# A decoder layer over 16 batches: step size jobs moved together, other work moved by one to three slots

## What was changed

The up job 3 goes ahead of the step size job 0, so that the four step size jobs stand together. One to three slots elsewhere go the squares, the readings of gate, in, proj and of the variance of the third norm, the silu of the skip gate, products of gate and up, one convolution, one product of step size and x, and in WKV the key differences (W_GAP), the products with v (W_EV) and the second step of the result (W_Y). No instruction is added or removed.

```diff
-        ("up", 1, 8, -2), ("proj", 0, 16, 1), ("up", 2, 8, -2), ("dl", 0, 2, 1), ("up", 3, 8, -2), ("dl", 1, 2, 1),
+        ("up", 1, 8, -2), ("proj", 0, 16, 1), ("up", 2, 8, -2), ("up", 3, 8, -2), ("dl", 0, 2, 1), ("dl", 1, 2, 1),
...
-A_SQ_1 = END["var23", 0] - SLOTS + 4
-A_SQ_2 = END["mean2", 0] + 6
+A_SQ_1 = END["var23", 0] - SLOTS + 3
+A_SQ_2 = END["mean2", 0] + 5
...
-A_VAR = {"var": END["var", 0] + 6, "var2": END["var2", 0] + 4, "var3": END["var3", 0] + 4}
+A_VAR = {"var": END["var", 0] + 6, "var2": END["var2", 0] + 4, "var3": END["var3", 0] + 6}
...
-A_IN = tuple(END["in", p] + (6, 5, 5, 5)[p] for p in range(4))
-A_GATE = tuple(END["gate", p] + (5, 5, 5, 5, 5, 6)[p] for p in range(6))
-A_PROJ = END["proj", 0] + 4
+A_IN = tuple(END["in", p] + (6, 5, 5, 6)[p] for p in range(4))
+A_GATE = tuple(END["gate", p] + (8, 6, 5, 5, 5, 5)[p] for p in range(6))
+A_PROJ = END["proj", 0] + 3
...
-SILU_G = END["sk", 3] + 4
+SILU_G = END["sk", 3] + 6
...
-D_UP = tuple(max(END["up", p] + 3, SILU_F + p) + (0, -1, 0, -1, 0, 0)[p] for p in range(6))
+D_UP = tuple(max(END["up", p] + 3, SILU_F + p) + (0, -1, -1, -2, 0, 0)[p] for p in range(6))
...
-G_CONV = tuple(END["in", p] + (8, 8, 9, 10)[p] for p in range(4))
-G_DX = tuple(SOFT + 2 * q + (3, 6, 5, 6)[q] for q in range(QN))
+G_CONV = tuple(END["in", p] + (10, 8, 9, 10)[p] for p in range(4))
+G_DX = tuple(SOFT + 2 * q + (3, 6, 4, 6)[q] for q in range(QN))
...
-W_Y = (18, 22)
+W_Y = (18, 20)
...
-W_GAP = 5
-W_EV = 11
+W_GAP = 3
+W_EV = 9
```

## The computation

```python
def _forward(resid, ...):                       # a state space block, E = 1024, N = 16, R = 128, K = 4
    rn = resid * rsqrt(mean(resid * resid) + EPS) * norm_w
    skip = rn @ skip_w.T                        # jobs "sk"
    x_in = rn @ in_w.T                          # jobs "in"
    conv = conv_b + sum(xp[:, k:k + L, :] * conv_w[:, k] for k in range(K))
    x = silu(conv)
    delta = softplus(x @ wd1.T @ wd2.T + wd2_b) # jobs "proj" and "dl" (the step size)
    A = -exp(A_log); Bm = x @ wB.T; Cm = x @ wC.T
    def step(h, inp):
        h = exp(d_l[:, :, None] * A) * h + (d_l * x_l)[:, :, None] * b_l[:, None, :]
        return (h, einsum('ben,bn->be', h, c_l))
    y = (scan of step + x * W_D) * silu(skip)
    return resid + y @ out_w.T                  # jobs "out"
x = _layernorm(x + _forward(x))
x = _layernorm(x + _wkv(time_decay, time_first, k=x, v=ctx))   # a scan over e1, e2, aa, bb, pp
x = _layernorm(x + down(silu(gate(x)) * up(x)))                # jobs "gate", "up", "down", hidden 1408
```

## Where the time went without the edit

| | |
|---|---|
| time, median of 3 runs | 2636.3 us (2634.98 to 2641.34) |
| the profiled execution | 2634.49 us, its span 2632.7 us |
| mean granted TensorE clock | 0.965 of full speed |
| TensorE busy | 2441.3 us, 93% |
| VectorE busy | 2344.6 us, 89% |
| ScalarE busy | 1796.2 us, 68% |
| GpSimd busy | 1850.8 us, 70% |

### Profiler output for the unedited kernel

How to read it: one execution, slowest core, us unless ns; L and a number is a source line. 1 busy time by engine, 2 the same in 40 slices (tenths; PEclk the granted TensorE clock), 3 DMA queues, 4 the chain that set the end, 5 groups by cost and what they waited for, 6 DMA issues and landing times. The chain is left out here.

```text
span 2632.7 us, 38490 instructions
## 1 busy us (share of the span) xinstructions
PE 2441.3 (93%) x13312; PEld 1796.6 (68%) x13312; DVE 2344.6 (89%) x1876; ACT 1796.2 (68%) x3817; POOL 1850.8 (70%) x939
## 2 busy tenths in 40 slices
PE   5658579999999999999999999999999999988888
PEld 4435347777777777777777777777777777756777
DVE  0689999999999999999999999999999999999431
ACT  3666677778776867777786877777686877756231
POOL 3677788786877778786877878687777878666110
PEclk9878789999999999999999999999999999989999
DMA  3768565757666585756657575756658575645333
GB/s 116 215 182 247 162 204 168 215 180 203 190 189 211 159 246 168 219 179 196 203 171 228 160 230 172 211 184 198 196 178 238 171 214 172 198 143 156 108 111 102
DMA packets 252978, 486.47 MB, mean 185 GB/s; under 512 B 30448, under 2 KB 162288, under 8 KB 248688
## 3 DMA queue, kind: packets, MB, share of 16 engines
q1 hardware_dynamic: 252784, 484.02, 61.6%
HBM read 432.78 MB, written 51.12 MB: 184 GB/s over the span
## 5 line engine op out<-in xcount | busy, mean ns | idle before, releaser
L918 POOL TENSOR_TENSOR u<-dx,bcs 128x1024 f32<-128x1024 f32 x512 | 1251.4, 2458 | 146.0 <-DVE ah_ps L710 142.8
L710 DVE TENSOR_TENSOR_SCAN ah_ps<-ah_ps,u 128x1024 f32<-128x1024 f32 x512 | 1171.4, 2288 | 66.9 <-ACT ah_ps L479 54.3
L479 ACT ACTIVATE ah_ps<-delta,neg_a 128x256 f32<-128x256 f32 x2048 | 863.6, 470 | 466.4 <-DVE hc L701 454.4
L1013 PE MATMUL job_ps<-xs,ring 128*128 128x256 f32 x2816 | 661.6, 386 | 2.5 <-DVE xs L701 2.5
L701 DVE TENSOR_TENSOR hc<-ah_ps,bcs 128x1024 f32<-128x1024 f32 x512 | 621.6, 1214 | 7.4
L1013 PEld LDWEIGHTS job_ps<-xs,ring 128*128 128x128 f32 x2816 | 523.8, 190 | 134.0 <-issue 65.5
L1013 PE MATMUL job_ps<-rn,ring 128*128 128x256 f32 x2048 | 500.1, 394 | 13.4 <-issue 7.0
L1013 PEld LDWEIGHTS job_ps<-rn,ring 128*128 128x128 f32 x2048 | 388.8, 195 | 120.2 <-issue 62.6
L1113 PE MATMUL y_ps<-hc,pick 128*32 128x256 f32 x4096 | 346.4, 405 | 97.9 <-DVE hc L701 97.9
L1013 PE MATMUL job_ps<-h_sb,ring 128*128 128x256 f32 x1408 | 327.4, 384 | 1.0 <-DVE h_sb L704 1.0
L918 POOL TENSOR_TENSOR xc<-xc,taps 128x512 f32<-128x512 f32 x192 | 245.2, 1277 | 89.3 <-ACT xc L547 79.2
(11 more groups left out here) (91 smaller groups left out, 2291.8 us busy)
## 6 DMA issues: line engine op xcount, KB each, us to landing
ring<-ffn_d SPq DMA_DIRECT2D x224, 512.0 KB, 4.4
ring<-in_blocks SPq DMA_DIRECT2D x208, 512.0 KB, 5.5
dx<-dx_d SPq DMA_DIRECT2D x512, 128.0 KB, 3.8
delta<-delta_d SPq DMA_DIRECT2D x512, 127.5 KB, 4.0
bcs<-bc_d SPq DMA_DIRECT2D x64, 256.0 KB, 7.7
delta_d<-e_sb SPq DMA_DIRECT2D x16, 1024.0 KB, 6.5
dx_d<-v_sb SPq DMA_DIRECT2D x64, 256.0 KB, 3.7
ring<-ffn_d SPq DMA_DIRECT2D x32, 384.0 KB, 6.8
```

The costliest lines, as they stand in the source:

```text
L479: ins = nc.scalar.activation(ah_ps[k // 2 % 2][:, g], delta[:, e % 2, g], ACT.Exp, scale=neg_a[:, G * e + g, m:m + 1])
L710: nc.vector.tensor_tensor_scan(ah, ah, flat(u[:, v % DEEP]), 0.0, ALU.mult, ALU.add).then_inc(s["scan"], 1)
L918: nc.gpsimd.tensor_tensor(out_, a, b_, op).then_inc(s_out, 1)
L1013: return nc.tensor.matmul(to, lhs, rhs, start=(k == 0), stop=(k == n - 1))
```

## Expected

TensorE was taken to bound the steady part; a third to a half of its 4 to 6 us would be won, nothing at either end: 2636 - 2 = 2634, say 2633 us, range 2608 to 2648.

## On the chip

The edit hardly moved the run time (+0.49%).

| | before | after |
|---|---|---|
| time, median of 5 runs | 2636.02 us | 2649.15 us (2647.11 to 2651.41) |
| the profiled execution, its span | 2634.49, 2632.7 us | 2647.35, 2645.6 us |
| mean granted TensorE clock | 0.965 | 0.963 |
| TensorE busy | 2441.3 us | 2447.4 us |
| VectorE busy | 2344.6 us | 2315.2 us |

The ratio of the times is 1.0049, with a 95% interval of 1.0037 to 1.0060: the kernel became 13 us slower. The period is the time between the starts of the silu of x (ScalarE, L668) in consecutive batches; 16 starts give 15 periods, of which the first three belong to the filling. Twelve periods times 1.09 us are 13.1 us, the whole of the measured difference; what lies ahead of and behind these twelve differs by 0.2 us in all between the two profiled executions. So the loss is one of the steady part, and can be looked for in a single batch.

A forecast was written before the change was run, and what follows sets the result against it.

The forecast's parts named there:

- no change as the likeliest case: Whole kernel: time within 0.3% of before, chance 0.45; faster by over 0.3% had 0.33, slower 0.22.
- way to slower: First gate reading, three slots later, holds its bank; TensorE stalls about 1 us per batch, 16 us, 2652 us; slower 0.22.
- TensorE bounds the steady part: Steady stretches: TensorE is busy 154.73 and 154.53 of 155 us, and its pace does not follow VectorE's.
- The rival that VectorE's waits for decay factors are the true limit: Half of VectorE's 12.1 us per four batches goes, about 24 us over 16 batches: 2612 us; faster by over 0.3% 0.33.
- TensorE's idle time, 0.27 to 0.47 us: Steady part: all that is left to win per 155 us; 4 to 6 us over some 13 stretches, 0.2%.
- None of this lies on TensorE's path: Steady part: shortened waits of other engines miss TensorE's path, so only a third to a half of 4 to 6 us comes.
- Later readings should shorten these: ScalarE's waits for job results, 14.8 us for the skip and 14.6 us for gate readings in 620 us, should shorten.
- GpSimd's wait: WKV: earlier key differences only move this wait, 21.9 us, since GpSimd already arrived before the peaks.
- The forecast that VectorE's wait for decay factors falls: About four batches: ScalarE's waits feed this wait of 12.1 us; shortening them was the change's likely gain.

## Looking back

### Why the prediction was wrong

The prediction said 2633 us, no change as the likeliest case; 2649.15 us were measured, 0.5% slower, just above the range. The range ended at 2648 us, below the 2652 us of the prediction's own way to slower.

**That TensorE bounds the steady part was right, in part.** In the eight kernels measured (before, after, and six with single pieces of the change put back or put in) the time between batches is some 149.1 us of TensorE's work plus its stops. VectorE's marked waits differ by more: 3.6 us per batch before and 6.8 after, while the period grew by 1.09 us. The rival that VectorE's waits for decay factors are the true limit falls: with ScalarE's two early readings alone put back they dropped from 12.1 to 7.1 us in 620 us, and the kernel took 2644.76 us, not 2612. But a sum of work and stops names no cause: it was VectorE and ScalarE that made the stops. The prediction also took TensorE's idle time, 0.27 to 0.47 us in two stretches of 155 us, as the most that could be won, and gave it 13 such stretches; 450 to 2300 us hold 12, and in one of them, 1695 to 1850 us, TensorE idled 1.12 us, most of it at the bank of the first down job. The Trainium skill, in the page Perfetto Trace Analysis, section Identifying the Most-Contended Engine, warns that TensorE's busy share is no good measure of how near it is to its limit. No run here tests that; as a measure of the stops the share served, as it fell from 154.73 to 153.66 of 155 us in the stretch from 1075 us, by 0.7%, and the mean period grew by 0.7%.

**The step that failed is "None of this lies on TensorE's path".** VectorE's and ScalarE's moved work does lie there, through the three banks that the jobs write in turn: a bank is free for the job three further on when VectorE or ScalarE has read it. Before the change VectorE freed the bank of the first down job at 1109.13 us and TensorE's third skip job took it at 1109.32; as that job began 0.10 us behind the release where it had to wait, the margin was about 0.1 us. In seven later batches of the same trace it was gone, and four times TensorE stood still there, up to 0.85 us. That stood in two timelines laid beside each other, not in a share of idle time: VectorE's 4 us of idle time in 155 lay elsewhere in the batch, with no marked wait between the product of gate and up for up job 3 and that release.

**The main cause of the loss** is that three pieces of work were put so early that their engine comes to them before TensorE is done, and as each engine takes its program in order, everything behind waits with them. VectorE multiplies gate and up of up job 3 one slot earlier and waits 1.62 us per batch; ScalarE reads proj and the last gate job one slot earlier; its wait for proj grows from 2.4 to 3.2 us per batch, and VectorE's wait for the decay factors behind it from 0.40 to 1.34 us (0.55 with the reading of proj and the product put back). VectorE then frees a bank late, and TensorE stands still 0.76 us per batch at the third skip job, 0.34 us within the first down job and 0.21 us more before proj. With these three put back and everything else of the change left in, the kernel took 2633.85 us, 0.9991 of the time before (0.9982 to 1.0000): the whole 13 us were back, with the period at 149.77 us. In the kernel before, the early product alone made 2656.62 us. The three bear different parts: the product and the reading of proj make VectorE late for the bank, and the reading of the last gate job holds the 0.21 us before proj. The Trainium skill says, in the page PSUM — Partial Sum Buffer, section Engine vs sequencer instructions, that the queues of VectorE, ScalarE and GpSimd are strictly first in, first out; the traces agree, as the 1.62 us wait for up job 3 held back a scan that needed nothing of it.

**The two causes hide each other.** With only the product put back the period stayed at 150.77 us; with only ScalarE's readings put back it was 150.51 us, of 150.72. In the first case the stop moved from the third skip job to the third step size job (0.95 us), which needs the bank of up job 3; in the second VectorE merely waited longer at the product (2.22 us). Of the two readings that of proj weighs more: with it and the product put back the kernel was at 2639.29 us, 1.0007 of before (0.9997 to 1.0016).

**"Later readings should shorten these", of ScalarE's waits for job results, did not come true, and was read from half of the diff.** The first two gate readings do come later, but the last one and proj come earlier, and behind those two stand the silu and decay factors that VectorE is short of. In 620 us ScalarE's wait for the skip jobs stayed at 14.7 us (14.8 before), that for the gate jobs rose from 14.6 to 27.2 and that for proj from 9.4 to 12.6. The 27.2 us cost nothing: they are the same in the kernel with the three pieces put back, where 2633.85 us were measured. GpSimd's wait, which the earlier key differences were to move, rose from 21.9 to 41.0 us, and to 47.2 in that same kernel, at no cost in time. The forecast that VectorE's wait for decay factors falls came true in the sum, 12.1 to 10.3 us, and was worth nothing.

**The way to slower was right in kind, wrong in place, and near in size by luck.** It named a bank held too long, 1 us per batch, 2652 us; no row gave that 1 us, and the bank meant was that of the first gate job, which caused no stop in the trace. It should have been the bank with the least margin.

**The order of the jobs**, the headline of the change, does not explain the loss: in the kernel with the three pieces put back it is still new, and the time is that of before. It is not free there either: the third step size job needs the bank of up job 3 as soon as VectorE has read it, and a stop of some 0.39 us per batch stays; its period is 149.77 us, that of the kernel before 149.36 to 150.26. It shortens the wait at an early product (1.62 us with it, 3.28 us in the kernel before with that product early). With only the product put back it is a condition of the stop of 0.95 us at the third step size job; with the old order put back too that stop became one of 0.47 us for the softplus, and the period 150.33 us.

What stays open: whether the 4.6 us between the changed kernel and that with the product alone put back (2649.15 and 2644.58 us) are an effect of the product. Their periods are the same. In the two profiled executions 5.3 us lie behind the last of the 16 silu starts, in the emptying at the end, and 4.5 of them are the same matmuls at a lower granted clock (last section). Single executions of one kernel lie 4 to 7 us apart, and most of the longer ones show the lower mean clock (the changed kernel: 2647.11 us at 0.965, 2651.41 at 0.961); that the clock is the cause in all of them is not shown. Why VectorE came later to that bank in some batches of the kernel before is open too: ahead of the two longest stops one VectorE instruction of unchanged size took 1.69 and 1.67 us, where it took 0.67 to 0.75 in the other batches.

### What to carry to other kernels

Where engines run fixed programs against each other, list for each result that TensorE's next job needs (a bank, an operand) when it was ready and when it was wanted, and treat a margin that is smaller than the move you plan as zero: here it was 0.1 us, and a slot is 149.63 / 64, some 2.3 us. Do so over several batches, as a margin can be gone in the next. Moving a piece of work earlier on an engine that would have to wait for it is a cost for all that stands behind it; look at each such piece in the waits view, and ask what the engine owes next. When undoing one part gives nothing back, look where the stop went before clearing that part: two causes in series show nothing until both are gone.

### What the runs showed of the hardware that was not expected

In the emptying at the end, where TensorE has gaps, its granted clock differs between executions: between 2550 and 2600 us it was 0.86 in the changed kernel and 0.97 in that with the product put back, and the same 176 matmuls of up and gate took 39.94 and 38.25 us. The windows view of that stretch and a group of eight matmuls in it, first the changed kernel, then the other:

```profile
2550.00:2600.00 50.00, 40.37 (x157) 33.69 (x157) 8.37 (x13) 13.74 (x20) 2.48 (x1) 0.86 0.31 95
2562.85 3.75 PE L1013 MATMUL job_ps<-sq_b,over_d 128*128 128x256 f32 x8 [3.58 <-issue]
```

```profile
2550.00:2600.00 50.00, 40.37 (x177) 34.28 (x176) 9.64 (x15) 13.76 (x20) 2.49 (x1) 0.97 0.33 105
2563.44 1.97 PE L1013 MATMUL job_ps<-sq_b,over_d 128*128 128x256 f32 x8 [3.58 <-issue]
```

From 2562 to 2567 us the granted clock was 0.50 in the changed kernel, the lower of its two levels, and 1.00 in the other, though TensorE had stood still for 3.58 us just before in both. These eight matmuls, the eight behind them (2.89 and 1.89 us) and the 176 add up to 4.5 us.

In the steady part, 455 to 2315 us, the clock is 1.00 in every window of both kernels, and once the pattern has set in the changed kernel repeats its period to within 0.03 us (150.71 to 150.74) twelve times over, where the kernel before wanders from 149.36 to 150.26, by its stops at the bank of the first down job.
